# Reordering the prologue of a three-layer kernel: stores of normalised rows ahead of the second weights, and the second half's transposes ahead of the first expert pass

### Which function is being tuned?

```python
def ffn(x):                                   # x: 16 x 256 x 128
    logits = x @ Wr + br                      # 8 experts
    idx, gates = argmax(logits), softmax(logits)[idx]
    for ei in range(8):
        h = gelu(xf @ W1[ei] + b1[ei])        # 128 -> 512
        y = h @ W2[ei] + b2[ei]               # 512 -> 128
        out = out + y * (gf * (idxf == ei))[:, None]
    return out
def attn(u):                                  # a scan over the 256 steps
    ...                                       # coefficients of a step from u
    z_new = d_t * (S_t * z - DT * A_t * S_t * y) + F_z
    y_new = d_t * (DT * S_t * z + S_t * y) + F_y
    return xs @ C.T + u @ D_mat.T
x = x + 0.5 * ffn(layernorm(x))
x = x + attn(layernorm(x))
x = x + 0.5 * ffn(layernorm(x))
```

### Which lines change?

SyncE now stores the first half's `xhl` rows before it issues the load of the second weights `w2`; the small bias loads go ahead of the second half's rows, and the weights of the recurrent layer go behind the placing of the second bias. In `ORDER` the four `norm` entries of the second half and its `logits` stand after `inverse` of the first half, ahead of the first tile, and no longer between tiles 11 to 16 of pass 0. `rank` and `inverse` of the second half stand one tile earlier, and VectorE's order follows.

```diff
@@ ORDER
-    ("tiles", 0, 0, 1), ("slot_gates", 0), ("tiles", 0, 1, 11), ("norm", 1, 0), ("tiles", 0, 11, 12), ("norm", 1, 1), ("tiles", 0, 12, 13),
-    ("norm", 1, 2), ("tiles", 0, 13, 14), ("norm", 1, 3), ("tiles", 0, 14, 16),
-    ("logits", 1), ("tiles", 0, 16, 18), ("rank", 1), ("tiles", 0, 18, 21), ("inverse", 1),
-    ("tiles", 0, 21, NS), ("gate", 1), ("tiles", 1, 0, 1), ("slot_gates", 1), ("tiles", 1, 1, 6), ("columns", 0, 0), ("columns", 0, 1),
+    ("norm", 1, 0), ("norm", 1, 1), ("norm", 1, 2), ("norm", 1, 3), ("logits", 1),
+    ("tiles", 0, 0, 1), ("slot_gates", 0), ("tiles", 0, 1, 17), ("rank", 1), ("tiles", 0, 17, 20), ("inverse", 1),
+    ("tiles", 0, 20, NS), ("gate", 1), ("tiles", 1, 0, 1), ("slot_gates", 1), ("tiles", 1, 1, 6), ("columns", 0, 0), ("columns", 0, 1),
@@ SyncE
             store_x(0)
-            load_x(1)
             sp.dma_start(b1[:], b1_in).then_inc(w2_loaded, 16)
             sp.dma_start(b2_left[:], b2_in.rearrange("o (p c) -> (o p) c", p=P)).then_inc(b2_loaded, 16)
+            load_x(1)
+            store_rows(0)
             sp.dma_start(w2[:], w2_in).then_inc(w2_loaded, 16)
-            for dst, src in ((proj_w, proj_w_in), (proj_b, proj_b_in), (out_w, out_w_in), (d_w, d_w_in)):
-                sp.dma_start(dst[:], src).then_inc(attn_loaded, 16)
-
-            store_rows(0)
             sp.wait_ge(b2_split, 1)
             for k in range(B_PARTS):
                 sp.dma_start(b2[k:k + 1, :].rearrange("o (p c) -> o p c", p=P), b2_parts[:, k, :])\
                   .then_inc(b2_placed, 16)
+            for dst, src in ((proj_w, proj_w_in), (proj_b, proj_b_in), (out_w, out_w_in), (d_w, d_w_in)):
+                sp.dma_start(dst[:], src).then_inc(attn_loaded, 16)
             store_x(1)
@@ VectorE
-            run(norm_1, copies(0, 10, 15), choose(1), copies(0, 15, 17))
+            run(norm_1, copies(0, 10, 15), choose(1), copies(0, 15, 16))
             place_1 = place(1)
             advance(place_1, 4)
-            run_beside(copies(0, 17, 20), place_1, 8)
-            run(place_1, index(1), copies(0, 20, NS), pair_gates(1), slot_sums(1), copies(1, 0, 2))
+            run_beside(copies(0, 16, 19), place_1, 8)
+            run(place_1, index(1), copies(0, 19, NS), pair_gates(1), slot_sums(1), copies(1, 0, 2))
```

### What does the profiler show before the change?

One profiled execution on the slowest core, in us unless ns is written; L12 is line 12 of the kernel. 1 busy time (PEld: TensorE's weight loads), 2 busy tenths in 40 slices (PEclk: granted clock), 3 DMA queues, 4 the chain that ended last, 5 costly groups with the idle time before them and its releaser, 6 DMA issues.

```text
span 407.6 us, 9576 instructions
## 1 busy us (share of the span) xinstructions
PE 317.3 (78%) x2638; PEld 252.1 (62%) x2638; DVE 278.0 (68%) x1355; ACT 212.2 (52%) x583; POOL 135.5 (33%) x159
## 2 busy tenths in 40 slices
PE   5503999988858799993496478289998978999990
PEld 4502999976743388961234272177876868899880
DVE  4996685364494999789889979987866986211110
ACT  2731677246537866521761068145742286677550
POOL 2005726127750014440000000275030053777641
PEclk9999999798875999997579557779999859999996
DMA  6996314002630001113000301233000313321110
GB/s 207 314 343 170 111 49 130 22 21 72 183 91 0 1 8 37 34 33 103 1 2 0 92 13 40 78 104 92 3 27 14 104 53 93 105 85 54 47 40 13
DMA packets 29312, 30.47 MB, mean 75 GB/s; under 512 B 4048, under 2 KB 24784, under 8 KB 29008
## 3 DMA queue, kind: packets, MB, share of 16 engines
q1 hardware_dynamic: 24144, 17.28, 13.8%
q0 software_dynamic: 5120, 12.59, 10.3%
HBM read 17.27 MB, written 12.58 MB: 73 GB/s over the span
## 4 chain that ended last, share of the span: by engine, by line
PE 50%; DVE 26%; issue 6%; DMA 5%; SPq 5%; ACT 4%; DVEq 1%; POOL 0%; POOLq 0%; ACTq 0%
PE y_ps L632 20%; PE h_ps L617 5%; DVE state L1260 5%; PE h_ps L619 5%; PE h_ps L618 4%; DVE step_pf L1256 4%; PE shared L670 3%; PE y_ps L628 3%; DVE stats L920 3%; PE shared L683 3%; DMA x_rows<-xhl 2%; PE shared L522 2%; SPq L360 2%; DVE fetched L1162 2%; PE h_ps L548 2%
## 5 line engine op out<-in xcount | busy, mean ns | idle before, releaser
L798 ACT ACTIVATE hT<-h_ps,b 128x128 f32<-128x128 f32 x368 | 105.0, 368 | 64.2 <-PE h_ps L619 63.9
L632 PE MATMUL y_ps<-w,hT 128*128 (+1 forms) x736 | 111.8, 297 | 0.8 <-ACT hT L798 0.8
L632 PEld LDWEIGHTS y_ps<-w,hT 128*128 128x128 f32 x736 | 93.9, 200 | 7.5 <-issue 0.8
L617 PE MATMUL h_ps<-xT,w 128*128 (+1 forms) x368 | 73.7, 230 | 5.4 <-ACT xT L788 3.3
L619 PE MATMUL h_ps<-xT,w 128*128 (+1 forms) x368 | 74.2, 231 | 0.0
L618 PE MATMUL h_ps<-xT,w 128*128 (+1 forms) x368 | 73.8, 230 | 0.0
L455 POOL DMA_INDIRECT fetched<-x_rows,from_row x32 | 30.6, 955 | 90.8 <-DMA x_rows<-xhl 80.8
L1260 DVE TENSOR_REDUCE state<-step_pf 128x16 f32<-128x48 f32 x256 | 51.3, 200 | 4.0
L1256 DVE TENSOR_TENSOR step_pf<-step_m,state 128x32 f32<-128x32 f32 x256 | 47.8, 187 | 4.7
L617 PEld LDWEIGHTS h_ps<-xT,w 128*128 (+1 forms) x368 | 38.3, 104 | 9.4 <-issue 5.4
L788 ACT ACTIVATE xT<-xT_ps 128x256 f16<-128x256 f16 x64 | 24.3, 384 | 28.9 <-PE xT_ps L601 15.6
(11 more groups left out here) (139 smaller groups left out, 525.8 us busy)
## 6 DMA issues: line engine op xcount, KB each, us to landing
x_rows<-x SPq DMA_DIRECT2D x16, 256.0 KB, 2.8
x_rows<-xhl SPq DMA_DIRECT2D x16, 256.0 KB, 2.4
x<-x_in SPq DMA_DIRECT2D x8, 256.0 KB, 4.9
step_pf<-w_in SPq DMA_DIRECT2D x1, 2048.0 KB, 11.7
w<-w_in SPq DMA_DIRECT2D x1, 2048.0 KB, 10.3
x<-new_rows SPq DMA_DIRECT2D x8, 256.0 KB, 4.1
fetched<-x_rows,from_row POOLq DMA_INDIRECT x32, 2.8
out_w<-out_w_in SPq DMA_DIRECT2D x1, 256.0 KB, 8.7
```

The source lines that it names most:

```text
L617: pe.matmul(o, high, x_high, start=True, stop=False)
L632: ins = pe.matmul(y_ps[i % 2][:, 0:D], hT[i % 2][:, c * P:(c + 1) * P], flat[:, bass.ds(e * F + c * D, D)], start=False, stop=(c == FC - 1))
L798: act.activation(hT[i % 2][:, c * P:(c + 1) * P], h_ps[i % 2][:, c * P:(c + 1) * P], ACT.Gelu, bias=b1[:, bass.ds(e * FC + c, 1)], scale=1 ...
```

### How long did it take before?

| what | value |
|---|---|
| time, median of 3 | 411.29 us |
| time of the profiled execution | 410.37 us |
| its span | 407.6 us |
| granted TensorE clock, mean of the span | 0.866 |
| busy: TensorE, VectorE, ScalarE, GpSimd | 78%, 68%, 52%, 33% |
| last low part (`xhl`) of the first half written | 22.15 us |
| sums of the indices of pass 0 (`inverse`) done on TensorE | 26.82 us |
| indices of pass 0 (`from_row`) written by VectorE | 27.63 us |
| last low part of the first weights written by VectorE | 33.53 us |
| first gather of pass 0 begun by GpSimd | 33.19 us |
| first transposes of gathered rows on TensorE | 37.21 us |
| first gather of pass 1 begun by GpSimd | 93.66 us |
| last rows of pass 0 finished on VectorE | 99.21 us |

### Did it help?

Run time went down by 1.7%.

The kernel after takes 403.44 us, median of 4 runs (401.71 to 404.79), against 410.63 us before (409.81 to 411.3). The ratio is 0.9828, with a 95% interval of 0.9804 to 0.9853: 7.2 us faster. The profiled execution took 404.79 us with a span of 402.7 us, the slowest of the four, so the pair of traces shows only 4.9 us. Part of the rest is a matter of that execution: the second half of the first rows reached VectorE at 10.02 us instead of 8.45 us, in code that the change doesn't touch, and VectorE began its lane table of the first half (`in_lane`, from which the indices are worked out) at 25.18 instead of 23.89 us.

What follows compares the result with a forecast made beforehand. Bounds: the first gather's wait for the row stores in the prologue, TensorE in the first pass. Start (gain 2 or loss 1.2 us) plus pass (5.8 + 3 - 1 - 1, about 7) gave 5.6 to 8.8 us: 411.3 - 7.3 = 404.0 us, range 400.5 to 407.5.

Steps and rivals of the forecast that it cites:

- The stores free the gathers over 5 us sooner: Prologue: stores ahead of the second weights release the gathers over 5 us sooner; VectorE's gate parts cap the gain at 2.2 us.
- The moved work ends at about 35 or 38.4 us: Prologue, TensorE: transposes add 4.4 us, router products 4.0 us at full clock or 7.0 us as in the prologue; equally likely.
- the late end: Prologue: router products take 7.0 us, moved work ends at about 38.4 us, first tile loses 1.2 us; about even odds.
- full-clock case: Prologue: router products take 4.0 us, moved work ends at about 35 us, first tile gains 2 us; about even odds.
- Four groups of transposes leave the pass: First pass, TensorE: four groups of transposes at 0.44 us each go, saving 1.8 us.
- The products leave the pass: First pass, TensorE: the second half's sixteen router products go, saving 4.0 us.
- about 3 us of low clock behind them: First pass: the low clock after the router products cost about 3 us over two tiles, expected back.
- about 1 us of waiting for the choice of experts: First pass: VectorE's choice of experts takes 3.1 us and ends about 1 us after TensorE wants it, a loss.
- about 1 us for one more tile at low clock behind the inverse: First pass: one more tile runs at the low clock after the inverse, a loss of about 1 us.
- What follows shifts with the end of the first pass: Pass 1, the scan, passes 2 and 3: they depend on the end of pass 0 and shift with it.
- the start: Prologue: the first tile gains 2 us or loses 1.2 us, about equally likely; 0.4 us as the mean.
- the two deductions of 1 us: First pass: about 1 us lost waiting for VectorE's choice of experts, about 1 us for a low-clock tile after the inverse.

### Why was the prediction right, and where a step was off?

Forecast were 404.0 us and a range of 400.5 to 407.5; measured are 403.44 us. The main cause of the gain is the one that was named first in size: work taken out of the first pass, whose time lies on TensorE. With the second half's 16 router products (32 instructions) put back into the pass alone, the kernel took 408.71 us instead of 403.43 us, 5.3 us of the 7.2. The second cause is the earlier stores of the normalised rows: done alone on the kernel before, they took 411.22 us down to 408.78 us, 2.4 us. Several of the steps were mis-sized, and their errors nearly cancel. Times "from the lane table" are counted from the start of VectorE's `in_lane` of the first half (23.89 us before, 25.18 us after), since executions differ by over 1 us up to there.

- *The stores free the gathers over 5 us sooner, but only up to 2.2 us is kept, as VectorE's gate parts end at 37.65 us.* Right. With the stores alone the first gather began 5.3 us earlier from the lane table (28.94 us instead of 33.19 in the span), the gate products waited 1.20 us for VectorE, and the time fell by 2.4 us.
- *The moved work ends at about 35 or 38.4 us, as the products run at the full or the low clock level; even odds.* Both ends occurred: the 32 product instructions took 4.06 us in the kernel after, with the first gathered transposes at 35.61 us, and 6.88 us in the kernel with the moved work alone (stores as before), with them at 38.81 us. The change of speed between these two is the two-level clock that the Trainium skill's page "TensorE: Matmul & The Clock Gate" describes in its Part 1, 1.2 and 2.4 GHz; by that rule, the trace agrees. By its own terms (26.82 + 4.4 + 7.0) the late end is 38.2 us, which changes nothing.
- *In the full-clock case the first tile gains 2 us.* This step was mis-sized. The gate products did come 2.3 us earlier from the lane table, but the second product back started only 0.6 us earlier (20.06 against 20.61 us). TensorE ran the first tile at the lower level in both kernels (hidden products 0.11 us each, 0.06 later), and came to the higher one at 18.4 us from the lane table before and 20.0 us after; the first product back took 2.00 instead of 1.09 us. I had a clock for the products in the sum, but none for the tiles behind them. It isn't fixed by the program either: with the same prologue, but rank and inverse one tile later, the second product back started 1.7 us earlier than before (18.9 us).
- *Four groups of transposes leave the pass, 1.8 us.* They left it, and it brought nothing measurable: with early stores and transposes in the prologue, but the products in the pass, the kernel took 408.71 us; with the early stores alone 408.78 us. The executions of the first spread over 5.5 us, and its mean is 0.7 us lower, so a gain of the order of 1 us may be hidden there. In its trace the first tiles gave back 0.9 us of the 1.8 (second product back 19.8 against 18.9 us from the lane table); where the rest went is open.
- *The products leave the pass: 4.0 us, and about 3 us of low clock behind them.* The mechanism was right, the sum of 7 us too large: 5.3 us. With the same products spread in four groups over four tiles of the pass, the clock stayed at 1.00 and the kernel took 405.71 us; so 1.6 to 3 us of it hang on the closed stretch, and 2.3 to 2.7 us, not 4, on the products themselves. Their own time in the four groups is 3.3 us. The 4.0 us of the forecast were not a full-clock time throughout: in the kernel before the recorded clock fell to 0.50 at about 76.4 us, 1.2 us before the products ended. Moreover, without any product ahead of it, tile 16 takes 3.1 us instead of about 2.0 in the kernel after, 0.56 us of it waiting for TensorE's own issue; with products in it, it took 2.8 us. So part of their time turned into another delay, which the forecast had not counted.
- *Against it: about 1 us of waiting for the choice of experts, and about 1 us for one more tile at low clock behind the inverse.* The first wait is there, but 0.56 us long. The second didn't come: behind the inverse the recorded clock was at 0.50 for 3.4 us after and 3.8 us before. With rank and inverse one tile later the kernel took 403.43 us, the time of the kernel after.
- *What follows shifts with the end of the first pass.* Right: from the lane table the last rows of the pass are begun 6.5 us earlier and the span ends 6.2 us earlier.

So the sum held partly by luck: the transposes (1.8 forecast, nothing measurable) and the products (7 forecast, 5.3 measured) were set too high, and the start (0.4 forecast as the mean of the two cases, 2.4 measured for the stores) and the two deductions of 1 us (nothing measurable) made up for it.

### What carries over to other kernels?

When work leaves a stage that lies on TensorE, count with it the speed of what comes after it, in both places: the pieces that leave, and the pieces that now follow them elsewhere. A closed stretch of 32 small product instructions cost the pass 5.3 us, of which 1.6 to 3 us were the slow tiles behind it; spreading the same instructions over four tiles took the kernel from 408.71 to 405.71 us, moving them out to 403.43 us. A small store that a gather waits for belongs ahead of a large load in the same queue; what it is worth is read from the next thing that the first tile needs, here 2.4 us of the 5.3 by which the gather came earlier.

### What did the runs show of the hardware?

- In all seven traces TensorE ran the first tile's hidden products at the lower level, 0.11 us each, and those after the rise at 0.06 us. The rise came at about 42 us at the earliest (with the stores alone, and with rank and inverse one tile later) and at 45.2 us at the latest (the kernel after); these last two have the same prologue, so the program alone doesn't set it. In the four traces with early stores and early transposes the record shows this stretch as a granted clock of 0.50 (mean 0.54 to 0.69 from 36 to 46 us), also where 3.1 to 3.4 us of idle time and no product lay between the transposes and the first tile. These are single traces; what sets it was not isolated.
- The clock fell while TensorE was fully busy: with the 32 product instructions in one stretch the record goes to 0.50 at about 76.4 us in the kernel before (they ran from 73.4 to 77.6 us, and TensorE had not idled since 70 us), and with the same instructions in four groups it stays at 1.00 from 70 to 88 us.
- The record's granted clock alone doesn't say how fast TensorE runs. It reads 1.00 in every trace until its first recorded change, whatever the speed. In the kernel with the moved work alone it reads 1.00 from 31 to 38 us, while the 32 products took 6.88 us there; in the kernel after it reads 0.99 from 31 to 35 us, and they took 4.06 us. The mean time of a known instruction has to be read beside it.
- VectorE began on the second half of the first rows, in code that is the same in all seven kernels, between 8.45 and 10.02 us. A single pair of traces can be off by over 1 us for that alone, as it was here.
